# Decay to the chunk's end taken from the last column of the exponentials, and the calls in another order

## The edit

`sums` makes two products for each block instead of three, and `decays` takes the exponential of 32 columns instead of 48. `decayed` reads its factor from the last column of `L` (for the chunk's last token the pairwise sum is the sum behind each token to the chunk's end), so it waits for its own chunk's `L` instead of its block's `decay`, and `between` waits for `decayed` of two chunks before, since it writes the same buffer. The calls of TensorE, ScalarE, VectorE and GpSimd stand in another order; there are as many `stay_warm` calls as before. Some semaphores that were shared are split in two.

```diff
-        decay = ring("decay", 2, [P, 3, NC, NH])
+        decay = ring("decay", 2, [P, 2, NC, NH])
...
             def decayed(g):
...
-                n, c = divmod(g, NC)
                 at(pool, gt_free, g + 1)
-                if c == 0:
-                    pool.wait_ge(decay_ready, n + 1)
-                v.tensor_tensor(xdec[g % 2][:, :, :], xdt[g % 2][:, :, :], heads(decay[n % 2][:, 1, c, :]), ALU.mult)\
+                at(pool, L_ready, g + 1)
+                v.tensor_tensor(xdec[g % 2][:, :, :], xdt[g % 2][:, :, :], heads(L[g % 2][:, :, Q - 1]), ALU.mult)\
                     .then_inc(xdec_ready, 1)
...
-                for k, w in enumerate((tri, low, ones)):
+                for k, w in enumerate((tri, ones)):
...
             def between(g):
                 at(act, diff_full, g + 1)
                 at(act, mt_ready, g - 1)
+                at(act, xdec_ready, g - 1)
                 f(L[g % 2][:, :, :], p_diff[:, :, :], ACT.Exp).then_inc(L_ready, 1)
...
-            project_x(0, 1)
-            project_x(0, 0)
-            differences(0)
             stay_warm(p_out)
+            differences(1)
             sums(0)
-            differences(1)
             stay_warm(p_out)
-            turn_in(1)
             stay_warm(p_out)
             differences(2)
...
+            scan_own(7)
+            past_values()
             gate_own(0)
-            past_values()
+            gate_own(1)
             out_own(0)
-            scan_own(7)
-            gate_own(1)
+            out_own(1)
             gate_own(2)
             gate_own(3)
-            gate_own(4)
-            out_own(1)
             out_own(2)
             out_own(3)
+            gate_own(4)
             gate_own(5)
+            out_own(4)
             gate_own(6)
-            out_own(4)
```

More of the change, by code:

```diff
@@ L354, in fade @@
                         pool.wait_ge(decay_ready, n + 1)
-                    v.tensor_tensor(faded[:, :, :], state[:, :, :], heads(decay[n % 2][:, 2, c, :]), ALU.mult)\
+                    v.tensor_tensor(faded[:, :, :], state[:, :, :], heads(decay[n % 2][:, 1, c, :]), ALU.mult)\
                         .then_inc(faded_ready, 1)
@@ L387, in make_late @@
                 after_mamba(pool)
-                v.memset(keep[:, :, :], 1.0).then_inc(rows_set, 1)
-                pool.wait_ge(rows_set, 7)
-                v.memset(keep[:, :, 0:1], 0.0).then_inc(rows_set, 1)
+                v.memset(keep[:, :, :], 1.0).then_inc(keep_set, 1)
+                pool.wait_ge(keep_set, 1)
+                v.memset(keep[:, :, 0:1], 0.0).then_inc(keep_set, 1)
                 for w in w4:
-                    v.memset(w[:, 0:2, 0:1], 0.0).then_inc(rows_set, 1)
+                    v.memset(w[:, 0:2, 0:1], 0.0).then_inc(keep_set, 1)
             def join_own(f_):
@@ L425, in _ @@
             steps(2)
-            steps(3)
+            carried_taps(0)
             gated_wout(0)
             gated_wout(1)
+            steps(3)
             masked(0)
             decayed(0)
+            fade(1)
+            masked(1)
             decayed(1)
-            carried_taps(0)
-            masked(1)
+            decayed(2)
+            steps(4)
             masked(2)
-            fade(1)
+            steps(5)
             fade(2)
-            steps(4)
-            decayed(2)
+            masked(3)
             decayed(3)
-            masked(3)
             fade(3)
+            masked(4)
             fade(4)
-            steps(5)
+            decayed(4)
             steps(6)
-            masked(4)
-            decayed(4)
+            steps(7)
             decayed(5)
+            masked(5)
+            fade(5)
             decayed(6)
-            steps(7)
-            fade(5)
-            masked(5)
+            fade(6)
+            steps(8)
             masked(6)
-            steps(8)
-            fade(6)
             masked(7)
+            add_input(0)
             carried_taps(1)
             decayed(7)
-            add_input(0)
+            steps(9)
             fade(7)
-            steps(9)
             steps(10)
             masked(8)
+            steps(11)
             decayed(8)
+            masked(9)
+            fade(9)
             decayed(9)
-            steps(11)
-            fade(9)
-            masked(9)
             decayed(10)
+            masked(10)
             add_input(1)
-            masked(10)
             fade(10)
+            steps(12)
             masked(11)
+            decayed(11)
+            steps(13)
             fade(11)
-            decayed(11)
-            steps(12)
-            steps(13)
+            decayed(12)
             steps(14)
             masked(12)
+            steps(15)
             fade(12)
-            decayed(12)
-            steps(15)
             masked(13)
+            decayed(13)
             masked(14)
-            decayed(13)
+            decayed(14)
             fade(13)
@@ L488, in _ @@
             hidden_sum(0)
-            decayed(14)
             fade(14)
@@ L492, in _ @@
             masked(15)
+            decayed(15)
             fade(15)
-            decayed(15)
             hidden_squares(1, 0)
@@ L810, in experts_out @@
                               stop=(j == NPR - 1), skip_group_check=True)
-                last.then_inc(att_step, 1)
+                last.then_inc(moe_step, 1)
             warm_up()
@@ L821, in _ @@
             stay_warm(p_out)
+            stay_warm(p_out)
             project_x(0, 2)
+            project_x(0, 0)
+            project_x(0, 1)
+            differences(0)
             stay_warm(p_out)
@@ L847, in _ @@
             project_x(1, 1)
-            turn_y(0)
             project_x(1, 0)
             chunk_back(1)
+            turn_y(0)
+            chunk_front(3)
+            sums(1)
             differences(3)
-            sums(1)
             project_out(0)
-            chunk_front(3)
             chunk_back(2)
             turn_y(1)
+            differences(4)
             project_z(1, 0)
@@ L859, in _ @@
             project_z(1, 1)
+            chunk_front(4)
+            turn_y(2)
             chunk_back(3)
-            turn_y(2)
-            chunk_front(4)
             project_out(2)
-            differences(4)
+            differences(5)
+            chunk_front(5)
+            chunk_back(4)
             turn_y(3)
-            chunk_front(5)
+            chunk_front(6)
             project_out(3)
-            differences(5)
-            chunk_front(6)
-            chunk_back(4)
+            differences(6)
@@ L871, in _ @@
+            turn_y(4)
+            chunk_back(5)
             turn_in(2)
-            differences(6)
+            project_out(4)
+            chunk_front(7)
             project_dt(2)
+            project_x(2, 0)
+            project_x(2, 2)
             project_x(2, 1)
[L875 to L878, removed]
             differences(7)
-            chunk_front(7)
             chunk_back(6)
+            turn_y(5)
             differences(8)
-            project_out(4)
@@ L884, in _ @@
             sums(2)
+            project_out(5)
             chunk_back(7)
-            turn_y(5)
+            mean_weight(1)
+            turn_y(6)
             project_z(2, 0)
-            project_out(5)
-            mean_weight(1)
             project_z(2, 1)
-            turn_y(6)
+            project_out(6)
             chunk_front(8)
-            project_out(6)
             differences(9)
+            turn_y(7)
             chunk_front(9)
-            turn_y(7)
+            project_out(7)
@@ L897, in _ @@
+            chunk_front(10)
+            differences(10)
             chunk_back(8)
-            chunk_front(10)
-            project_out(7)
-            differences(10)
+            turn_in(3)
+            chunk_back(9)
+            project_x(3, 1)
             turn_y(8)
-            chunk_back(9)
-            turn_in(3)
-            project_out(8)
[L905 to L909, removed]
+            project_x(3, 0)
@@ L910, in _ @@
+            project_dt(3)
+            chunk_front(11)
+            differences(11)
+            project_x(3, 2)
+            project_out(8)
             chunk_back(10)
+            project_z(3, 0)
             turn_y(9)
-            project_x(3, 2)
+            project_z(3, 1)
+            differences(12)
             project_out(9)
+            chunk_front(12)
+            turn_y(10)
             chunk_back(11)
-            project_z(3, 0)
-            turn_y(10)
-            project_z(3, 1)
+            sums(3)
@@ L925, in _ @@
             project_out(11)
+            chunk_back(12)
+            differences(14)
             chunk_front(14)
-            differences(14)
-            chunk_back(12)
+            turn_y(12)
+            differences(15)
             ffn_turn(0)
-            differences(15)
+            chunk_back(13)
             ffn_up(0, 0)
+            ffn_up(0, 1)
             chunk_front(15)
-            ffn_up(0, 1)
-            chunk_back(13)
-            turn_y(12)
             ffn_up(0, 2)
@@ L955, in _ @@
```

(228 more changed lines are left out.)

87 lines of the change are left out of this document (36 added, 51 removed).

## The computation

```python
# stage 1: two Mamba2 layers (4 heads of 64, state of 64), then layernorm
z, xBC, dt = split(layernorm(h) @ in_w.T)
dt = softplus(dt + dt_bias)
xh, Bm, Cm = split(silu(causal_conv4(xBC) + conv_b))
state = exp(dt * A) * state + (dt * xh) * Bm       # for each token
y = state . Cm + D * xh
h = h + rmsnorm(y * silu(z)) * rms_w @ out_w.T
# stage 2: feed-forward with ternary weights and an exact gelu, then layernorm
# stage 3: attention in the style of RWKV, with running sums of exp(k) and exp(k) * v
out = (sigmoid(R) * (A / B)) @ Wo.T + bo           # then layernorm
# stage 4: 16 experts, 2 of 4 groups, then the 4 best; silu(g) * u, down, weighted sum
```

## The kernel as it stood

| | before |
|---|---|
| time, median of 3 | 202.12 us (201.25 to 202.83) |
| the profiled execution's own time | 202.43 us |
| its span on the slowest core | 200.6 us |
| TensorE busy (matmul) | 186.5 us, 93% |
| VectorE busy | 155.6 us, 78% |
| ScalarE busy | 128.7 us, 64% |
| GpSimd busy | 90.4 us, 45% |
| TensorE idle until something came, largest source | 2.8 us in 3 waits, `att_out` for VectorE's line 1809 |

### One profiled run, no edit

The page is one execution under the profiler, slowest core; times in us unless marked ns, Lnnn a source line. Parts: engine busy times, 40 slices in busy tenths (PEclk is TensorE's granted clock), DMA queues, the critical chain, the costliest instruction groups (busy, mean ns, idle before and its releaser), DMA issues.

```text
span 200.6 us, 3525 instructions; the slowest of 8 cores (198.0 to 200.6 us)
## 1 busy us (share of the span) xinstructions
PE 186.5 (93%) x1116; PEld 146.9 (73%) x1116; DVE 155.6 (78%) x445; ACT 128.7 (64%) x308; POOL 90.4 (45%) x124
## 2 busy tenths in 40 slices
PE   7799999999999999999899999999999899678990
PEld 3556868867678886776699765878777699577880
DVE  3478589868799679985888986537769989985983
ACT  2257987986659948888663556925468359924440
POOL 4045577465679647739489400870015323400000
PEclk9969999999999999999999999999999999999998
DMA  5799990000000000000000000000000000000000
GB/s 85 188 261 292 233 340 29 0 3 2 0 0 3 2 0 3 2 0 0 0 5 0 0 0 3 0 0 0 5 2 0 0 3 0 0 0 3 0 0 26
DMA packets 3704, 7.47 MB, mean 37 GB/s; under 512 B 1507, under 2 KB 1763, under 8 KB 3559
## 3 DMA queue, kind: packets, MB, share of 16 engines
q1 hardware_dynamic: 3687, 7.26, 13.4%
HBM read 7.12 MB, written 0.13 MB: 36 GB/s over the span
## 4 chain that ended last, share of the span: by engine, by line
PE 68%; DVE 15%; ACT 9%; DMA 3%; issue 3%; SPq 1%; DVEq 0%; ACTq 0%
PE p_y L608 5%; PE p_diff L576 5%; PE turn L553 5%; PE turn L731 4%; PE p_ds L613 3%; PE p_out L632 3%; DMA x<-in_x 3%; PE p_y L601 2%; ACT L1172 2%; PE turn L569 2%; PE turn L718 2%; PE p_gt L586 2%; PE p_ds L809 2%; DVE w L1802 2%; PE p_gt L676 2%
## 5 line engine op out<-in xcount | busy, mean ns | idle before, releaser
L1567 DVE SCALAR_TENSOR_TENSOR acc<-turn,par,acc 128x511 f32<-128x511 f32 (+2 forms) x36 | 26.2, 744 | 3.7 <-ACT acc L1125 3.3
L311 POOL TENSOR_TENSOR st<-a,cst 128x512 f32<-128x512 f32 x16 | 17.5, 1102 | 17.2 <-DVE a L1552 11.0
L336 POOL TENSOR_TENSOR mt<-gm,L 128x512 f32<-128x512 f32 x16 | 20.4, 1273 | 10.0 <-DVE gm L1575 6.0
L397 POOL TENSOR_TENSOR w<-run,w 128x512 f32<-128x512 f32 x8 | 10.6, 1327 | 30.0 <-DVE run L1796 30.0
L1172 ACT ACT_TABLE_LOAD x16 | 20.5, 1283 | 0.3
L576 PE MATMUL p_diff<-st,cst 128*128 128x512 f32 x32 | 16.6, 602 | 0.1
L608 PE MATMUL p_y<-xdt,mt 128*128 128x64 f32 x128 | 16.1, 268 | 0.0
L608 PEld LDWEIGHTS p_y<-xdt,mt 128*128 128x128 f32 x128 | 15.6, 192 | 0.0
L553 PE MATMUL turn<-u,win 128*128 128x512 f32 x24 | 13.7, 665 | 0.4 <-DVE raw L1540 0.4
L345 POOL TENSOR_TENSOR xdec<-xdt,decay 128x256 f32<-128x256 f32 x16 | 10.2, 642 | 6.8 <-DVE btok L1577 6.8
L1138 ACT ACTIVATE L<-p_diff 128x512 f32<-128x512 f32 x16 | 9.5, 591 | 4.1 <-PE p_diff L576 3.9
(11 more groups left out here) (291 smaller groups left out, 535.5 us busy)
## 6 DMA issues: line engine op xcount, KB each, us to landing
watt<-in_watt SPq DMA_DIRECT2D x1, 1536.0 KB
win<-in_win SPq DMA_DIRECT2D x2, 322.0 KB, 4.9
x<-in_x SPq DMA_DIRECT2D x2, 256.0 KB, 4.4
wvn<-in_wvn SPq DMA_DIRECT2D x1, 512.0 KB
wo<-in_wo SPq DMA_DIRECT2D x1, 512.0 KB
gproj<-in_gproj SPq DMA_DIRECT2D x1, 512.0 KB
uproj<-in_uproj SPq DMA_DIRECT2D x1, 512.0 KB
dproj<-in_dproj SPq DMA_DIRECT2D x1, 512.0 KB
```

What stands on the lines that cost most here:

```text
L311: v.tensor_tensor(st[g % 2][:, :, :], a[n % 2][:, c, :].unsqueeze(2).broadcast_to([P, NH, Q]), tri.unsqueeze(1).broadcast_to([P, NH, Q]), ...
L336: v.tensor_tensor(mt[g % 2][:, :, :], gm[g % 2][:, :].unsqueeze(1).broadcast_to([P, NH, Q]), L[g % 2][:, :, :], ALU.mult).then_inc(mt_read ...
L397: v.tensor_tensor(w4[f_][:, 2:, 1:], run[f_][:, :, 0:OWN], w4[f_][:, 2:, 1:], ALU.add).then_inc(ab_ready, 1)
L1567: v.scalar_tensor_tensor(acc[:, j, late:], turns[XBANK[i]][:, 0:TT - late], par[:, l, w:w + 1], acc[:, j, late:], ALU.mult, ALU.add).then_ ...
```

## Expected

TensorE's list was taken as the bound (93% busy, 68% of the chain): 202.1 - 0.6 (third product) - 0.2 (attention's output) - 0.2 (gaps closed) = 201.1 us, range 198.6 to 203.3 us.

## On the chip

Change in run time: +9.6%.

The changed kernel took 221.31 us (median of 4 runs, 220.95 to 221.59), against 201.69 us for the kernel before beside it: a ratio of 1.096, 95% interval 1.091 to 1.102. That is 19.6 us slower, where 201.1 us was forecast, 1.0 us faster than the 202.1 us it started from.

The account below looks back on a forecast made before the run.

Parts of the forecast that it names:

- Only work that leaves TensorE, or an order that closes its few gaps, can move the time.: First stage's chunks: TensorE's list bounds the kernel, busy 93% of the span, 68% of the chain that ended last.
- the same work in a slightly different interleaving: Rest of TensorE's list in the new order: 0.2 us for gaps closed, an estimate with nothing firm beneath it.
- The third product, 0.6 us.: Block sums on TensorE: dropping one of three products saves about 0.19 us, in three of four blocks, about 0.6 us.
- The whole gain at full clock, 1.0 us.: Whole kernel: terms of 0.6, 0.2 and 0.2 us taken from 202.1 us, giving 201.1 us.
- The attention's output, 0.2 us.: Last sixteen `att_out` instructions: handing over VectorE's `out_own` products earlier gains at most about 0.2 us.
- The wait that `decayed` no longer has for the block's sums brings nothing.: GpSimd's `decayed`: no gain, since its 6.8 us of idle time was ended by VectorE's `btok`, not the decay.
- The rival, GpSimd falling behind, about 206 us.: `between` waits for late `decayed`, delaying `L` and TensorE 0.64 us in eight of sixteen chunks; slower by over 1%: 0.15.
- the 15% for slower: Whole kernel: chance of 0.15 for a time slower by over 1%.

## Afterwards

### Why the prediction was wrong

**The main cause.** The change costs 19.6 us in the comparison because TensorE ran at a granted clock of 0.81 from about 14 us to about 173 us of the kernel, and not because of anything in its sum. In one run of the changed kernel four cores with a mean clock of 0.85 took 218.0 us on average, and the other four, with 0.99, took 196.9 us. What brings the lower clock about is the new opening, the order of TensorE's first calls up to the first chunk, on a chip that is prone to it: on one chip the kernel before with only this opening exchanged took 224.36 us, with 4 to 6 of 8 cores held down (mean clock under 0.9) in each of four runs, and the changed kernel with the old opening took 203.14 us, with no core held in ten runs. The changed kernel itself did not run on that chip; with its third product put back it took 224.28 us there, with 2 to 8 cores held in each of four runs. Which chip the comparison ran on is not known. On another chip the changed kernel itself was never held and took 200.06 us, 0.6% under the kernel before (ratio 0.994, 0.992 to 0.996).

**"Only work that leaves TensorE, or an order that closes its few gaps, can move the time."** This is the step of the prediction that failed. It counted TensorE's work in microseconds read at full clock, and took that clock as given, since the profile before had 1.00 nearly all along (0.988 to 1.000 as the mean of each core). The reordering outside the attention's output, the opening among it, was put down as "the same work in a slightly different interleaving", worth 0.2 us. In the result TensorE has 8 instructions fewer and 23.3 us more of busy time. The share that made TensorE the bound (93% busy, 68% of the chain) is also what lets a lower clock go through to the end: of the about 159 us spent at 0.81, 19% would be 30 us of TensorE's work foregone (an estimate), and some 21 us came out as time, the difference between held and other cores of one run.

**The third product, 0.6 us.** Right in mechanism. The sums of a block went from six instructions in 0.58 us to four in 0.42 us, even at the lower clock.

**The whole gain at full clock, 1.0 us.** On a chip where no core was held the changed kernel gained 1.2 us (200.06 against 201.23 us). That this is near the sum is luck. There, the core spans with a mean clock of 0.993 or more have a median of 196.1 us in the changed kernel (41 of 56) and 198.6 us in the kernel before (160 of 168), 2.5 us less. But in each of its seven runs the slowest core, which sets the time, was one with a clock of 0.986 to 0.988. The profiled one, core 4, spent some 3 us near 110 us at 0.50 (the two 8s in its clock line) with TensorE busy. So the order gained more than was counted for it, and about half of that was lost to these short stretches; in the kernel before, the slowest core was one below 0.993 in 8 of 21 runs.

**The attention's output, 0.2 us.** Too small. With the clock at 1.00 the stretch from the end of the last gathering product to the end of the last `att_out` took 12.05 us (166.03 to 178.08 us), where it took 13.54 us before (166.95 to 180.49 us), 1.5 us less. The prediction had bounded the gain by how soon TensorE could finish behind VectorE's last product, and kept the end of VectorE's list fixed; but that moved too. VectorE ran two scans of 1.2 us between the gathering's end and its last product before, and one after, because `scan_own(6)` now stands ahead of `past`, which waits for the gathering. The scans in VectorE's timeline, before and then in the changed kernel at full clock:

```profile
168.72 1.22 DVE L1796 TENSOR_TENSOR_SCAN run<-keep,w 128x514 f32<-128x514 f32 x1
...
172.27 1.22 DVE L1796 TENSOR_TENSOR_SCAN run<-keep,w 128x514 f32<-128x514 f32 x1
```

```profile
169.04 1.23 DVE L1796 TENSOR_TENSOR_SCAN run<-keep,w 128x514 f32<-128x514 f32 x1
```

The prediction read the order behind `past` and not the one ahead of it.

**The wait that `decayed` no longer has for the block's sums brings nothing.** Right for the old order only. With the third product put back under the new order, `decayed` on a core that was not held (clock 0.991) waited 6.6 us for the block's exponentials, and TensorE 2.6 us for GpSimd's next product.

**The rival, GpSimd falling behind, about 206 us.** It was on the right side for a cause that did not occur. It had `between` wait for a late `decayed`. In the changed kernel GpSimd's `decayed` waited for `btok` of VectorE (8.3 us) and 0.8 us for `L`, and ScalarE's `L` waited for TensorE alone (3.0 of 3.3 us), not for `decayed`. The range and the 15% for slower had no room for a change of clock.

**What stays open.** Which difference in the opening matters (a second `stay_warm` ahead of the first wide product, the wide products in a row, the four `stay_warm` behind them, the later place of `sums`, or nine `stay_warm` calls in place of ten) was tried only on chips on which the changed kernel was not shown to fall. On one of these the changed kernel with three `stay_warm` back between its wide products had four cores held in 3 of 13 runs, so the wide products in a row are not needed for a fall. Nor is it known which chip the recorded comparison ran on, why one chip is prone to it, or what sets off the short stretches at 0.50 with TensorE busy.

### What to carry to other kernels

Where a kernel on all cores keeps TensorE busy for nearly all of the span (93% here), read the granted clock of each core ahead of anything else. The order of the calls in the first 15 us set it here for the next 159 us. A kernel's time is that of its slowest core, so a gain on the typical core (2.5 us here) can shrink to half at the time (1.2 us) when one core in each run loses some microseconds of clock. A difference of this kind belongs to kernel and chip together: run the kernel and its variants side by side on one chip, include the unaltered kernel as a control, and use a second chip before a schedule is thrown away or kept. Within one run, cores that were held and cores that were not are the cleanest comparison there is.

### What the hardware showed that was not expected

```profile
core 0: 202.7 us, clock 0.979
core 1: 200.3 us, clock 0.991
core 2: 219.9 us, clock 0.859
core 3: 220.7 us, clock 0.858
```

It lasted about 159 us and ended with TensorE fully busy on both sides (3.00 of 3 us from 170 to 173 us at 0.81, and 3.00 of 3 us from 173 to 176 us at 0.95). In the kernel before with the opening of the changed one it began at 14 to 15 us and ended between 173 and 176 us as well. The same section says that the limit is held while the load lasts; here it ended earlier, under load.
